# Grouped causal attention: one score pass with softmax by rows in place of two score passes

### What does this kernel compute?

```python
# S = 256, H = 256, NH = 32 query heads, KVH = 4 key/value heads, HD = 128
h = _rmsnorm(hidden_states, ln1_w)
q = _rope((h @ Wq).reshape(B, S, NH, HD), pos)
k = _rope((h @ Wk).reshape(B, S, KVH, HD), pos)
v = (h @ Wv).reshape(B, S, KVH, HD)
k, v = repeat(k, 8, axis=2), repeat(v, 8, axis=2)
scores = einsum('bqhd,bkhd->bhqk', q, k) / sqrt(HD)
scores = where(causal, scores, -1e9)
attn = softmax(scores, axis=-1)
o = einsum('bhqk,bkhd->bqhd', attn, v).reshape(B, S, NH * HD) @ Wo
x = resid + o
```

### Which lines change?

The stage computes the scores once. They are made by rows, in three terms (`scores`): six matmuls of 128 columns into the one SHORT bank, six of 256 into one of two LONG banks by turns. `maxima` reduces these banks; `exps` takes exp(score - maximum) of each head with the maximum as bias and the row sum as a second result (four activations), into `prob`, by rows. `inverses` is then a reciprocal of four numbers per row, and GpSimd's `normalise_probs` scales the probabilities in place. `turn_probs` turns them, six f32 transposes of 128x128 on TensorE into the banks TURN0 and TURN1; ScalarE (`copy_first`, 512 columns) and VectorE (`copy_second`, 256) copy them into `probT` for `values`. `o_high` and `o_low` read the values straight from PSUM, and `o_low` moves from GpSimd to VectorE. The first pass, the shifts, sums, spreads and the division go, with their constants and DMAs (two mask seeds become one). The eight tiles of v, made ahead of the loop, use the banks TURN0, TURN1, AV, OUT, the two LONG banks, AV and OUT; so the long banks hold tiles of v before their first masks. On TensorE the order of a step becomes scores(n), the first piece, turn_probs(n-2), values(n-3), project(n-4), the second piece, with 4 passes behind N. The weight splits move: wo_high(p) from step 4p+4 to 4p+2, wo_low(p) from 4p+5 to 4p+3. The weights wk and wv get buffers of their own.

The core of the diff (removed functions are those named above):

```diff
-    PV, PD, PO = 4, 5, 7
-    P1_LONG, P1_SHORT, P2_LONG, P2_SHORT, PIECE, AV, SPREAD, OUT = range(8)
+    LT, LV, PO = 2, 3, 4
+    OR, PR = 4, 3
+    LONG, SHORT, TURN0, TURN1, PIECE, AV, OUT = (0, 1), 2, 3, 4, 5, 6, 7
...
+        def normalise_probs(e, n):
+            e.wait_ge(s_inv, n + 1)
+            long, short = heads(prob[:, n % PR, 0:2 * S]), heads(prob[:, n % PR, 2 * S:3 * S])
+            over = lambda t, w: inv[:, n % 2, :, t:t + 1].to_broadcast([P, 2, w])
+            e.tensor_tensor(short, short, over(0, P), ALU.mult).then_inc(s_nrm, 1)
+            e.tensor_tensor(long, long, over(1, S), ALU.mult).then_inc(s_nrm, 1)
...
             def scores(n):
...
+                e.wait_ge(s_ms, n + 1)
+                short = heads(ps[:, SHORT, 0:S])
+                for j in range(2):
+                    mm = three(short[:, j, :], [(qH[:, p % 2, j, a:a + P], qL[:, p % 2, j, a:a + P],
+                                                 kH[:, g, a:a + P], kL[:, g, a:a + P])], first=False)
+                mm.then_inc(s_sc, 1)
+                e.wait_ge(s_ml, n + 1)
+                long = heads(ps[:, LONG[n % 2], :])
+                for j in range(2):
+                    mm = three(long[:, j, :], [(qH[:, p % 2, j, a + P:a + S], qL[:, p % 2, j, a + P:a + S],
+                                                kH[:, g, a:a + S], kL[:, g, a:a + S])], first=False)
+                mm.then_inc(s_sc, 1)
+            def turn_probs(s):
+                e.wait_ge(s_nrm, 2 * s + 2)
                 if s >= 1:
+                    e.wait_ge(s_e0, s)
+                    e.wait_ge(s_e1, s)
...
+                for j in range(2):
+                    e.transpose(first[:, j, 0:P], short[:, j, :], core.ident[:])
+                    mm = e.transpose(first[:, j, P:S], long[:, j, 0:P], core.ident[:])
+                mm.then_inc(s_pt, 1)
+                for j in range(2):
+                    mm = e.transpose(second[:, j, :], long[:, j, P:S], core.ident[:])
+                mm.then_inc(s_pt, 1)
...
             for n in range(N + PO):
+                new = [*of_step.get(n, ())]
                 if n < N:
-                    first_scores(n)
-                if 0 <= n - 1 < N:
-                    scores(n - 1)
-                if 0 <= n - PV < N:
-                    spread(n - PV)
-                    values(n - PV)
-                for i in [*of_step.get(n, ())][:1]:
+                    scores(n)
+                for i in new[:1]:
                     piece(i)
+                if 0 <= n - LT < N:
+                    turn_probs(n - LT)
+                if 0 <= n - LV < N:
+                    values(n - LV)
...
             def exps(n):
...
+                for t, bank, at in ((0, ps[:, SHORT, 0:S], 2 * S), (1, ps[:, LONG[n % 2], :], 0)):
+                    e.wait_ge(s_max, 2 * n + t + 1)
+                    w = (t + 1) * P
+                    for j in range(2):
+                        ins = e.activation(prob[:, n % PR, at + j * w:at + (j + 1) * w], bank[:, j * w:(j + 1) * w],
+                                           ACT.Exp, bias=nmax[:, n % 2, j, t:t + 1],
+                                           accum_out=rsum[:, n % 2, j, t:t + 1])
+                    ins.then_inc(s_ex, 1)
...
         @block.scalar
...
+                if n + 1 < N:
+                    mask_long(n + 1)
+                if n < N:
+                    exps(n)
+                if 0 <= n - LT < N:
+                    copy_first(n - LT)
+                if n + 1 < N:
+                    mask_short(n + 1)
+                if 0 <= n - LV < N:
+                    o_high(n - LV)
...
         @block.vector
...
+                if 0 <= n - LV - 1 < N:
+                    o_low(n - LV - 1)
+                if 0 <= n - 1 < N:
+                    inverses(n - 1)
                 if n < N:
                     maxima(n)
...
                     residual(n - PO - 1)
+                new = [*of_step.get(n, ())]
+                for i in new[:1]:
                     rotate(i)
+                if 0 <= n - LT < N:
+                    copy_second(n - LT)
+                for i in new[1:]:
+                    rotate(i)
```

More of the change, by code:

```diff
@@ L1805, in stage_attention_1 @@
                                                          "piece_low"))
[L1806 to L1811, removed]
+        s_ml, s_ms, s_sc, s_max = (sem(n) for n in ("long_bank_masked", "short_bank_masked", "scores", "maxima"))
+        s_ex, s_inv, s_nrm = (sem(n) for n in ("probs", "inverses", "probs_normed"))
+        s_pt, s_e0, s_e1 = (sem(n) for n in ("probs_turned", "first_keys_copied", "second_keys_copied"))
+        s_av, s_oh, s_ol = (sem(n) for n in ("values_summed", "o_high", "o_low"))
         s_out, s_add = sem("projected"), sem("added")
@@ L1814, in stage_attention_1 @@
         seq = lambda b: slice(b * S, (b + 1) * S)
-        two = lambda a: a[:, None, :].to_broadcast([P, 2, P])
+        heads = lambda a: a.rearrange("p (h k) -> p h k", h=2)
         @block.sync
@@ L2008, in scores @@
-                both = [w[:, p % 2, :, a:a + S] for w in (qH, qL)]
-                e.wait_ge(s_m2, 2 * n + 1)
-                three(long, [(*keys, *both)], first=False, last=False)
-                e.wait_ge(s_D, n + 1)
-                e.matmul(ps[:, P2_LONG, :], ones16[:], shift[:, n % 2].rearrange("p c q -> p (c q)"),
-                         start=False, stop=True, skip_group_check=True).then_inc(s_p2, 1)
-                short = ps[:, P2_SHORT, 0:S].rearrange("p (h q) -> p h q", h=2)
-                keys = [w[:, g, a + P:a + S] for w in (kH, kL)]
@@ L2016, in scores @@
-                both = [w[:, p % 2, :, a + P:a + S] for w in (qH, qL)]
-                e.wait_ge(s_m2, 2 * n + 2)
-                three(short, [(*keys, *both)], first=False, last=False)
-                e.matmul(short, ones16[:], shift[:, n % 2, 1:4:2, :], start=False, stop=True, skip_group_check=True)\
-                    .then_inc(s_p2, 1)
-            def sums(m):
-                e.wait_ge(s_ex, 4 * m + 4)
-                e.wait_ge(s_max, min(2 * m + 3, N))
-                if m >= 1:
-                    e.wait_ge(s_inv, m)
-                for k in range(2):
-                    for c in range(4):
-                        s, j = 2 * m + c // 2, c % 2
-                        if k == 0:
-                            mm = e.matmul(ps[32 * c:32 * c + 32, P1_SHORT, S:2 * S], ones[:],
-                                          probT[:, s % 4, j * S:(j + 1) * S], start=True, stop=False)
-                        else:
-                            mm = e.matmul(ps[32 * c:32 * c + 32, P1_SHORT, S + P:2 * S], ones[:],
-                                          probT[:, s % 4, 2 * S + j * P:2 * S + (j + 1) * P], start=False, stop=True)
-                mm.then_inc(s_sum, 1)
```

250 lines of the change are left out of this document (73 added, 177 removed).

### Where does the old version spend its time?

The page is one execution under the profiler, slowest core; times in us unless marked ns, Lnnn a source line. Parts: engine busy times, 40 slices in busy tenths (PEclk is TensorE's granted clock), DMA queues, the critical chain, the costliest instruction groups (busy, mean ns, idle before and its releaser), DMA issues. The chain is left out here.

```text
span 1515.2 us, 23771 instructions
## 1 busy us (share of the span) xinstructions
PE 1322.7 (87%) x8591; PEld 982.0 (65%) x8591; DVE 957.4 (63%) x1625; ACT 791.7 (52%) x1590; POOL 619.5 (41%) x556
## 2 busy tenths in 40 slices
PE   5787688798899578886789999999999779999998
PEld 4664455543487345434567777777777668888887
DVE  5773865478645688854777777777787564343444
ACT  2554114264432256673577767777878444444442
POOL 5110101101154521203556766766665445555553
PEclk8999878899999779987899999999999979999999
DMA  2000400200000100002000000000000033323231
GB/s 71 2 2 1 113 2 0 72 34 0 1 1 2 39 2 2 2 1 82 14 8 15 22 22 15 22 22 15 15 22 8 8 103 107 120 98 121 97 121 52
DMA packets 29379, 55.17 MB, mean 36 GB/s; under 512 B 6490, under 2 KB 16154, under 8 KB 29188
## 3 DMA queue, kind: packets, MB, share of 16 engines
q1 hardware_dynamic: 29284, 53.91, 11.1%
HBM read 52.58 MB, written 1.21 MB: 36 GB/s over the span
## 5 line engine op out<-in xcount | busy, mean ns | idle before, releaser
L2643 DVE TENSOR_TENSOR e_act<-e_gated,ps 128x512 f32<-128x512 f32 x66 | 45.4, 688 | 158.0 <-POOL e_gated L2448 158.0
L1876 POOL TENSOR_TENSOR a_raw<-a_prod 128x512 f32<-128x512 f32 x72 | 99.2, 1378 | 51.8 <-DVE a_prod L2280 51.8
L1881 POOL TENSOR_TENSOR a_q_low<-a_raw,a_q_high 128x512 fp32r<-128x512 f32 x64 | 82.8, 1294 | 87.4 <-ACT a_q_high L2140 87.4
L2277 DVE TENSOR_TENSOR a_prod<-ps,a_rot 128x512 f32<-128x512 f32 x72 | 49.7, 691 | 93.9 <-PE ps L1925 93.7
L2448 POOL TENSOR_TENSOR e_gated<-e_gate,e_wb 128x512 f32<-128x512 f32 x66 | 85.1, 1290 | 49.9 <-ACT e_gate L2569 44.4
L2148 ACT ACTIVATE a_shift<-ident,a_nmax 128x128 bf16<-128x128 f32 x256 | 81.9, 390 | 32.4 <-DVE a_nmax L2289 31.8
L1885 POOL TENSOR_TENSOR a_o_low<-a_o,a_o_high 128x512 fp32r<-128x512 f32 x64 | 82.7, 1293 | 37.5 <-ACT a_o_high L2191 35.6
L2439 POOL TENSOR_TENSOR e_we_low<-e_we,e_we_high 128x768 fp32r<-128x768 f32 x33 | 60.8, 1844 | 89.7 <-ACT e_we_high L2574 85.3
L1643 DVE SCALAR_TENSOR_TENSOR m_acc<-ps,m_conv_w,m_acc 128x1020 f32<-128x1020 f32 (+2 forms) x60 | 76.0, 1274 | 30.3 <-ACT m_acc L1563 28.9
L1397 PE MATMUL ps<-m_ln_T,m_win 128*128 128x512 f32 x192 | 88.1, 614 | 4.2 <-DMA m_win<-in_m_winT 3.5
L2569 ACT ACTIVATE e_gate<-ps 128x512 f32<-128x512 f32 x66 | 39.3, 597 | 93.2 <-PE ps L2502 93.1
(11 more groups left out here) (440 smaller groups left out, 4242.4 us busy)
## 6 DMA issues: line engine op xcount, KB each, us to landing
e_wb<-token_weights SPq DMA_DIRECT2D x32, 512.0 KB, 4.0
e_we<-in_experts SPq DMA_DIRECT2D x33, 384.0 KB, 3.1
a_wq<-in_a_wq SPq DMA_DIRECT2D x16, 256.0 KB, 2.8
a_wo<-in_a_wo SPq DMA_DIRECT2D x16, 256.0 KB, 2.7
m_win<-in_m_winT SPq DMA_DIRECT2D x2, 1024.0 KB, 8.9
nf_pickU<-in_nf_pickU SPq DMA_DIRECT2D x1, 1152.0 KB
nf_raw<-in_ffn_w SPq DMA_DIRECT2D x3, 352.0 KB
x<-in_x SPq DMA_DIRECT2D x4, 256.0 KB, 5.5
```

Source lines behind the costliest of these rows:

```text
L1876: e.tensor_tensor(raw[:, i % 2, :], prod[:, i % 2, 0, :], prod[:, i % 2, 1, :], ALU.add).then_inc(s_raw, 1)
L1881: e.tensor_tensor(low_part, raw[:, i % 2, :], high_part.bitcast(F32), ALU.subtract).then_inc(s_xl, 1)
```

### What were the times without the change?

| | us |
|---|---|
| median of three runs | 1519.9 (1519.86 to 1524.31) |
| the profiled execution, its own time | 1517.0 |
| its span, first to last instruction | 1515.2 |

### Faster or slower?

The edit saved 3.8% of the run time.

The changed kernel takes 1467.8 us (median of four runs, 1457.0 to 1468.9) where the kernel before, on the same chip, takes 1522.1 (four runs, 1519.9 to 1530.5): a ratio of 0.962, 95% interval 0.956 to 0.968. The forecast was 1454, range 1438 to 1488: the sign and the range hold, and the gain of 54.3 us is smaller than the 65.6 forecast. Repeated on another chip with five rounds it is 1462.8 (1458.8 to 1464.0) against 1516.0, ratio 0.964 (0.961 to 0.967).

A forecast was written before the change was run, and what follows sets the result against it. TensorE's own work was taken to bound the loop. Savings of 36.7 us (steps 13 to 59), 12.8 (start) and 16.1 (end) sum to 65.6: 1519.9 - 65.6 = 1454 us, range 1438 to 1488.

The forecast's parts named there:

- What bounds the loop: Attention loop over n, two heads of one sequence per step: TensorE's own work sets it, 6.77 us a step before.
- The step: One loop pass on TensorE: 4.04 us stays, long scores 0.69, short 0.66, transposes 0.65, seams 0.10; sum 6.14, ends 5.92 and 6.46.
- seams: Switches between score, transpose and value matmuls on TensorE: between nothing and 0.2 us a step, taken as 0.10.
- The others keep up: Other engines stay within TensorE's 6.14 us a step: VectorE at most 6.1, ScalarE not the bound, GpSimd 5.1 to 5.35 on average.
- the rival of the half rate: GpSimd's in-place scaling with broadcast operand takes 4.0 us, its step 7.34 sets the loop: 1526 us, slower; chance 0.03.
- the GpSimd rival: GpSimd's operations stretch 1.2 times, its step reaches 6.4 to 6.7 us and bounds the loop: 1488 us; chance 0.12.
- The ring of the short bank: One buffer: scores(n+1) wait for mask_short(n+1), behind exps(n), behind maxima(n); free at about 4.5 of 6.14 us, no miss forecast.
- The hand schedule of steps 1 to 3: Loop start: these steps take 5.3, 4.5 and 4.7 us; step 13 begins at 813 instead of 825.84, 12.8 us less.
- Key steps: Six steps with a piece of keys behind the piece of queries: extra cost 1.4 + 0.95 = 2.35 us in place of 4.27.
- The end: From step 60 to the last projection: 14.2 + 16.5 = 30.7 us instead of 46.85, 16.1 less.
- The clock in the loop: Clock stays at its upper level; rival: transposes pull TensorE to 1.2 GHz, up to 1847 us, chance 0.01.
- all three upward ones: Range terms above 1454: 6.46 us a step +19, key steps as before +11, no gain at the start +13.

The follow-up runs named there:

- ScalarE's order edited: Changed kernel with `high` and `copy_first` moved behind exps and the short filling in ScalarE's step: 1449.9 us (six runs), ratio 0.956.
- the nine profiles: Profiles of the changed kernel and its edited variants, which don't differ ahead of the stage's first `a_normed`; it comes at 694.1 to 703.7 us.

### Why was the prediction right, and where it was off?

**What bounds the loop: right.** TensorE has no idle time in mid-stage, before and after.

**The step: right, 6.10 for 6.14.** Transposes 0.65 as forecast. Short scores 0.62 (0.66 forecast, bounds 0.54 to 0.69). Long scores 0.76 for 0.69: the 0.07 more is the seam ahead of them (0.17 from the first to the second, then 0.12). A seam of the other sign stands ahead of the short ones (0.06). Without seams the forecast's parts make 6.04, so 0.06 of the 0.10 taken for seams is left. Six short ones in a chain, for which no row of before stood, come every 0.11 us, against 0.117 for 256 columns. By the Trainium skill ("TensorE: Matmul & The Clock Gate", section on weight-path perf modes), which has no fast weight loading for FP32, they would stand at the upper end, 0.69, if fp32r counts as FP32, which the section does not say. Their spacing, six times 0.11, agrees with it.

**The others keep up: right, with room.** VectorE 44.72 / 9 = 4.97 a step, ScalarE 4.58, GpSimd 4.66. GpSimd's lines in the loop of the changed kernel (mean ns after the busy time):

```profile
L1862 POOL TENSOR_TENSOR a_raw<-a_prod 128x512 f32<-128x512 f32 x62 | 80.2, 1294 | 76.5 <-DVE a_prod L2202 76.5
...
L1875 POOL TENSOR_TENSOR a_prob<-a_prob,a_inv 128x512 f32<-128x512 f32 x61 | 63.5, 1041 | 0.0
L1874 POOL TENSOR_TENSOR a_prob<-a_prob,a_inv 128x256 f32<-128x256 f32 x61 | 37.5, 615 | 15.7 <-DVE a_inv L2219 15.7
```

The scaling takes 1.04 and 0.615 us (1.04 to 1.29 and 0.72 forecast): the rival of the half rate is out. The rotation's add falls from 1378 ns to 1294, the rate of the other forms, so the stretching on which the GpSimd rival rested went away with the change rather than spreading. Why it went no run tells apart.

**The ring of the short bank: right in mid-stage, wrong at the start.** 4.26 us of 6.10 where 4.5 of 6.14 was forecast. But the route that the forecast followed (reduction, exps, `copy_first`, filling) has no `high` in it, though `high` is the first operation of ScalarE's step. In mid-stage it is over before the maxima come, so leaving it out did no harm. At the start it waits for an add that waits for a rotation, and the exps and the filling wait with it. The hand schedule of steps 1 to 3 (5.3, 4.5, 4.7) fits a kernel with another order: with ScalarE's order edited the steps are 5.03, 3.94 and 4.62, where the changed kernel has 6.91, 7.37 and 5.32, and the start to scores(13) takes 79.6 us, where the forecast has 813 - 732.35 = 80.7; as changed it takes 86.7. The step that failed is thus this one: the ring was followed by its own operations and not in the order of the engine that carries them. A second term that was not in the sum is the clock, about half from 750.6 to 757, behind that wait.

**Key steps: 3.2 for 2.35.** The piece (1.4) and the stall for its rotation (0.85 for 0.95) are as forecast. The missing part is the same one: `high` of the key piece waits 4.10 us for GpSimd, the exps behind it are late, and TensorE pays 0.25 and 0.46 in the next two steps. With exps ahead of `high` it is 2.6. Four such pieces in the middle are 3.5 us over the forecast, the shorter step gives 47 x 0.04 = 1.9 back, and a few plain steps of 6.17 (below) add 0.3: the 1.9 of the ledger.

**The end: right, 31.4 for 30.7.** The last projection is issued at 1155.93. The three full steps are as forecast, 14.3; the drain takes 17.1 where the hand schedule has 15.1 to 16.5. Between it and the expert stage nothing changed (4.6 and 4.5 us).

**The clock in the loop: right, 1.00.** The rule of the Trainium skill ("TensorE: Matmul & The Clock Gate", PE-mode transpose) that transposes do not count as a busy engine does not show here, with six or with twelve of them a step, always among other matmuls; no run has transposes alone.

**Outside the stage: +6.8 us, not forecast and not the change's.** 5.2 of it lie ahead of the stage, within the 9.6 us by which the early stages differ between the nine profiles; the other 1.6 lie behind it, where the nine profiles have 307.9 to 309.5 us for what the kernel before does in 307.8, so they are within that spread too. In the median against median comparison of the five rounds the gain is 53.2 us, in the first result 54.3.

**The range.** It holds with 1467.8, and partly because it allowed 13 us for a start that gains nothing; 6.0 of these were needed. Its upper end of 1486 is not the sum of its terms, for all three upward ones together make 1454 + 19 + 11 + 13 = 1497. The ends give back 6.8 + 15.5 = 22.3 us, close to the 20 under which the forecast called itself wrong.

### What carries over to other kernels?

A bank with one buffer is a ring through every engine that touches it. Follow it in each engine's written order, with all that stands ahead in that order, and do it separately for the first steps and for the irregular ones: reserve in mid-stage (1.8 us of 6.1 here) says nothing about them. In an engine's loop put what the bottleneck waits for ahead of what serves a later step; here a reordering of ScalarE alone is worth 10 us of loop, against the 57 of the whole change.

### What did the runs show of the hardware?

- A wait of TensorE at the start of its dense work is paid more than once: behind 2.85 us idle the granted clock fell from 1.00 to about half for some 6.6 us; behind 1.50 us (short filling left behind `high`) the windows 740 to 750 have 0.81 and 0.85, where the scores right behind the wait still take 1.51 us but the piece after them 2.57 instead of 1.37; behind 0.85 and 0.98 us it stayed at 1.00.
- A matmul of 128 columns with weights of its own is hardly cheaper than one of 256: 0.11 us against 0.117. An f32 transpose of 128x128 costs the same 0.11, six or twelve in a row.
- In some stretches the plain step is 6.17 instead of 6.10, from one step to the next and for 3 to 14 steps (in the second profile of the changed kernel, steps 46 to 59); its matmuls of 256 columns then come every 0.120 instead of 0.117 us. The run with doubled transposes has this pace in all its plain steps. The clock row shows 1.00 in both. What sets this pace stays open.
- GpSimd can be 92% busy beside TensorE without one wait of TensorE in plain steps.
